# Field pairs of a recommendation tower: four of six partner chunks copied by DMA, diagonal blocks through DRAM, two banks for x1

**Trace summary.** How to read it: one execution, slowest core, us unless ns; L and a number is a source line. 1 busy time by engine, 2 the same in 40 slices (tenths; PEclk the granted TensorE clock), 3 DMA queues, 4 the chain that set the end, 5 groups by cost and what they waited for, 6 DMA issues and landing times.

```text
span 267.6 us, 3691 instructions
## 1 busy us (share of the span) xinstructions
PE 228.8 (85%) x1306; PEld 196.1 (73%) x1306; DVE 181.8 (68%) x225; ACT 165.8 (62%) x260; POOL 137.2 (51%) x130
## 2 busy tenths in 40 slices
PE   1873457977948999999899999998999999879996
PEld 1853444755736788998777889876788998669994
DVE  3499958689824989767769985776988659552200
ACT  6922034564638889426998963389898157799122
POOL 4778778787777887787778778750000000000000
PEclk9996756899995999999999999999999999999999
DMA  6996000021121001111220021212001010210000
GB/s 185 272 369 210 6 10 7 5 30 19 21 31 23 12 5 21 18 18 19 28 35 9 8 29 11 27 15 32 8 0 23 4 25 0 33 19 0 2 0 0
DMA packets 25713, 10.63 MB, mean 40 GB/s; under 512 B 21880, under 2 KB 24536, under 8 KB 25487
## 3 DMA queue, kind: packets, MB, share of 16 engines
q1 hardware_dynamic: 21663, 9.36, 14.4%
q0 software_dynamic: 4032, 1.04, 4.3%
HBM read 7.82 MB, written 0.00 MB: 29 GB/s over the span
## 4 chain that ended last, share of the span: by engine, by line
POOL 51%; PE 23%; issue 15%; ACT 7%; DMA 2%; DVE 1%; POOLq 0%; ACTq 0%
POOL emb L350 51%; PE gz_ps L478 7%; ACT gram_sb L657 3%; PE x_ps L446 2%; PE x_ps L447 2%; PE x_ps L448 2%; PE sel_ps L427 1%; ACT prod_hi L657 1%; PE gz_ps L468 1%; ACT embT L657 1%; PE gz_ps L470 1%; PE gz_ps L469 1%; DMA emb<-tbl_dram,ids_sb 1%; DMA ids_sb<-ids_dram 1%; PE sel_ps L641 1%
## 5 line engine op out<-in xcount | busy, mean ns | idle before, releaser
L350 POOL DMA_INDIRECT emb<-tbl_dram,ids_sb x126 | 137.0, 1088 | 40.9 <-issue 38.1
L827 DVE TENSOR_TENSOR prod_lo<-prod,prod_hi 128x1024 fp32r<-128x1024 f32 x48 | 58.6, 1221 | 24.0 <-ACT prod_hi L657 23.6
L657 ACT ACTIVATE prod_hi<-prod 128x1024 fp32r<-128x1024 f32 x64 | 60.4, 946 | 17.4 <-DVE prod L853 16.6
L853 DVE TENSOR_TENSOR prod<-sel_ps,base_sb 128x1024 f32<-128x1024 f32 x48 | 58.4, 1219 | 9.8 <-PE sel_ps L427 7.6
L446 PE MATMUL x_ps<-prod_hi,w_hi 128*128 128x512 f32 x96 | 40.2, 419 | 5.0 <-DVE prod_lo L827 3.4
L657 ACT ACTIVATE gram_sb<-gz_ps 128x320 f32<-128x320 f32 x64 | 42.5, 772 | 2.6 <-PE gz_ps L470 2.6
L478 PEld LDWEIGHTS gz_ps<-gram_sb,w_sb 128*128 128x128 f32 x312 | 37.1, 192 | 2.7 <-ACT gram_sb L657 1.7
L447 PE MATMUL x_ps<-prod_lo,w_hi 128*128 128x512 f32 x96 | 38.8, 404 | 0.0
L448 PE MATMUL x_ps<-prod_hi,w_lo 128*128 128x512 f32 x96 | 38.3, 399 | 0.0
L478 PE MATMUL gz_ps<-gram_sb,w_sb 128*128 128x128 f32 x312 | 37.7, 276 | 0.5 <-ACT gram_sb L657 0.5
L427 PE MATMUL sel_ps<-embT,sel_r 78*128 78x512 f32 x96 | 33.2, 430 | 2.2 <-ACT embT L657 1.1
(11 more groups left out here) (120 smaller groups left out, 313.8 us busy)
## 6 DMA issues: line engine op xcount, KB each, us to landing
w_sb<-w_dram SPq DMA_DIRECT2D x1, 2496.0 KB, 15.9
e_diag<-e_rows SPq DMA_DIRECT2D x128, 19.5 KB
emb<-tbl_dram,ids_sb POOLq DMA_INDIRECT x126, 2.4
wt_sb<-wt_dram SPq DMA_DIRECT2D x2, 512.0 KB, 16.7
gram_sb<-tables_a_dram SPq DMA_DIRECT2D x1, 640.0 KB, 4.7
gram_sb<-tables_b_dram SPq DMA_DIRECT2D x1, 640.0 KB, 7.1
prod<-w0a_dram SPq DMA_DIRECT2D x1, 448.0 KB
prod<-w0b_dram SPq DMA_DIRECT2D x1, 448.0 KB
```

The lines of the kernel that those rows point to most:

```text
L350: pool.indirect_dma_start(emb[:, tile, f * D:(f + 1) * D], None, tables[f], bass.IndirectOffsetOnAxis(ap=ids_sb[:, tile * F + f:tile * F + ...
L657: return nc.scalar.activation(o, i, ACT.Copy)
L827: return nc.vector.tensor_tensor(o, whole, hi, ALU.subtract)
L853: nc.vector.tensor_tensor(prod[:, s, :, :], sel_ps[s % 2][:, :, :], base, ALU.mult).then_inc(mult_done, 1)
```

**Starting point.**

| what | value |
| --- | --- |
| device time, median of 3 runs | 267.53 us (267.12 to 269.32) |
| profiled execution, device time / span | 269.44 us / 267.6 us |
| TensorE matmul busy | 228.8 us (85%) |
| VectorE busy | 181.8 us (68%) |
| ScalarE busy | 165.8 us (62%) |
| GpSimd busy | 137.2 us (51%), 126 lookups |
| DMA, mean over the span | 40 GB/s, 10.63 MB |
| first product on VectorE starts | 40.97 us |
| chain that ended last | lookups 51%, TensorE 23%, issue 15%, ScalarE 7% |

**Reference program.**

```python
# e: [512, 39, 16], 39 embedding tables looked up by ids; W: 0.02 * randn
e = jnp.stack([tbl_0[ids[:, 0]], ..., tbl_38[ids[:, 38]]], axis=1)
outs, x = [], e
for W in (W0, W1):                       # W0 [128, 39*39], W1 [128, 128*39]
    inter = (x[:, :, None, :] * e[:, None, :, :]).reshape(B, -1, D)
    x = jnp.einsum('bid,hi->bhd', inter, W)
    outs.append(x.sum(axis=-1))
z = jnp.concatenate(outs, axis=-1)
h = jnp.concatenate([z, dense_ctx], axis=1)            # [512, 272]
h = jnp.maximum(h @ W_top1 + b_top1, 0.0)
h = jnp.maximum(h @ W_top2 + b_top2, 0.0)
y = h @ W_top3
```

**Patch.** The 780 pairs are laid out anew. Each column now has four steps in this order: PICKED (two chunks selected by TensorE, as before), REST (14 pairs left over), and two TURNED steps of two chunks each. A turned chunk is the column's base rows rotated by a fixed number of rows, so it is copied by DMA from base_sb into prod, three transfers a chunk, and the product is made in place; REST is loaded by six transfers. The transposes and e_rows for the diagonal blocks go: the split embeddings are stored to DRAM (four transfers a column) and read back to e_diag (eight a column), with the column of ones as a 40th field. x1 alternates between two PSUM banks; z gets its own bank. Ten small-table fields of tiles 1 and 2 (four before) come from one-hot matmuls ahead of tile 0, in three batches of eight, with the one-hots made by ScalarE. The three-part split of the dense inputs moves into tile 0. Some matmuls whose results are not used are added ahead of tile 0 and in it (keep_busy).

```diff
-LATE = 4
+LATE = [SMALL, NA, NA, 4]
+LATER = [(t, f) for t in range(1, TILES) for f in range(LATE[t])]
+BATCH = 8
...
+PICKED, REST, TURNED = 0, 1, (2, 3)
+ROUND = 3 * F
+TURNS = [13, 21, 33, 45]
+BY_PE = CHUNKS - len(TURNS)
...
         @block.sync
-            def diagonals(tile):
-                for c in range(-1 if tile > 0 else 0, 0 if tile == TILES else COLS - 1):
-                    sp.wait_ge(t_free, t_count(tile, ("tr", c)))
-                    for g in range(GB):
-                        rows = slice(g * D, (g + 1) * D)
-                        sp.dma_start(e_diag[c % COLS][rows, :, :, g, 0:F].bitcast(F32),
-                                     e_rows[rows, c % 2, :, :].rearrange("p n (s f) -> p n s f", s=2),
-                                     ).then_inc(diag_in[c % COLS], 16)
+            def store_emb(tile, c):
+                if c == 0:
+                    sp.wait_ge(emb_lo_done, count(tile, PARTS, PARTS))
+                for g in range(NG):
+                    to = bass.AP(e_dram, ((tile * COLS + c) * GB * D * NG + g) * 2 * GF,
+                                 [[D * NG * 2 * GF, GB], [NG * 2 * GF, D], [1, 2 * GF]])
+                    sp.dma_start(to, emb_split[slice(c * CB + g * GB, c * CB + (g + 1) * GB), :, :]
+                                 ).then_inc(emb_stored[c], 16)
+            def diagonal(tile, c):
+                if (tile, c) == (0, 0):
+                    sp.wait_ge(diag_zero, COLS)
+                sp.wait_ge(emb_stored[c], 16 * NG * (tile + 1))
+                if tile > 0:
+                    sp.wait_ge(g_done, count(tile, SLOTS, NG * (c - COLS + 1)))
+                for k in range(GB):
+                    sp.dma_start(e_diag[c][slice(k, P, GB), k, :, :].bitcast(F32),
+                                 e_dram[tile, c, k, :, :, :]).then_inc(diag_in[c], 16)
+            def load(tile, c):
+                base = base_sb[:, c % 2, :]
+                sp.wait_ge(t_free, t_count(tile, ("base", c)))
+                for s in (REST,) + TURNED:
+                    if tile > 0 or c > 0:
+                        sp.wait_ge(lo_done, count(tile, SLOTS, STEPS * (c - 1) + s + 1))
...
+                    if s == REST:
+                        for r in (0, 32, 64):
+                            for a in range(2):
+                                at = LEFT_AT + a * LEFT
+                                sp.dma_start(rest[r:r + LEFT, a, :], base[at:at + LEFT, :]).then_inc(loaded[s], 16)
+                    else:
+                        for a in range(2):
+                            i = 2 * (s - TURNED[0]) + a
+                            o, k = TURNS[i], ROUND - TURNS[i]
+                            to = prod[:, PLACE[s], a, :]
+                            sp.dma_start(to[0:k, :], base[o:ROUND, :]).then_inc(loaded[s], 16)
+                            sp.dma_start(to[k:ROUND, :], base[0:o, :]).then_inc(loaded[s], 16)
+                            sp.dma_start(to[ROUND:P, :], base[EXTRA * i:EXTRA * (i + 1), :]).then_inc(loaded[s], 16)
+            for t in range(TILES):
+                load(t, 0)
+                store_emb(t, 0)
+                store_emb(t, 1)
+                load(t, 1)
+                diagonal(t, 0)
+                store_emb(t, 2)
+                load(t, 2)
+                diagonal(t, 1)
+                store_emb(t, 3)
+                load(t, 3)
+                diagonal(t, 2)
+                diagonal(t, 3)
...
         @block.tensor
-            def emb_rows(tile, c):
-                t_turn(tile, ("tr", c))
-                for g in range(NG):
...
             def partners(tile, n):
                 c, s = divmod(n, STEPS)
-                if tile > 0 or n >= 2:
-                    pe.wait_ge(mult_done, count(tile, SLOTS, n - 1))
+                if s != PICKED:
+                    return
+                if tile > 0 or c > 0:
+                    pe.wait_ge(mult_done, count(tile, SLOTS, n - STEPS + 1))
...
+                for a in range(BY_PE):
+                    mm = nc.tensor.matmul(sel_ps[0][:, a, :], selector(1 + a), column(c), start=True, stop=True)
                 mm.then_inc(sel_done, 1)
             def main(tile, n):
...
-                if s == 0 and (tile > 0 or c > 0):
-                    pe.wait_ge(x1_taken, count(tile, COLS, c))
+                if s == 0 and (tile > 0 or c > 1):
+                    pe.wait_ge(x1_taken, count(tile, COLS, c - 1))
                 pe.wait_ge(lo_done, count(tile, SLOTS, n + 1))
+                x1 = x1_pss[c % 2]
...
+            def keep_busy(times, n):
+                for _ in range(times):
+                    nc.tensor.matmul(sel_ps[1][:, 0, 0:n], small_a[0:KEYS_A, 0:P], small_a[0:KEYS_A, 0:n],
+                                     start=True, stop=True)
             small_first()
-            small_later()
+            spread_batch(0)
+            spread_batch(1)
+            find_batch(0)
+            spread_batch(2)
+            find_batch(1)
+            find_batch(2)
+            keep_busy(2, 512)
...
         @block.vector
             def multiply(tile, n):
                 c, s = divmod(n, STEPS)
-                dve.wait_ge(sel_done, count(tile, SLOTS, n + 1))
-                if s == 0:
+                k = tile * COLS + c
+                if s == PICKED:
+                    dve.wait_ge(sel_done, k + 1)
                     dve.wait_ge(t_free, t_count(tile, ("base", c)))
+                else:
+                    dve.wait_ge(loaded[s], 6 * 16 * (k + 1))
...
+                    other = sel_ps[0][:, :, :] if s == PICKED else prod[:, PLACE[s], :, :]
+                    base = base_sb[:, c % 2, :].unsqueeze(1).to_broadcast([P, 2, 512])
+                    nc.vector.tensor_tensor(prod[:, PLACE[s], :, :], other, base, ALU.mult).then_inc(mult_done, 1)
```

More of the change, by code:

```diff
@@ L37 @@
 SMALL = NA + NB
-LATE = 4
+LATE = [SMALL, NA, NA, 4]
+LATER = [(t, f) for t in range(1, TILES) for f in range(LATE[t])]
+BATCH = 8
+BATCHES = [LATER[i:i + BATCH] for i in range(0, len(LATER), BATCH)]
 B_ROW = 32
@@ L47 @@
 ROWS_IN_B = 80
-def base_fields():
-    extra = list(range(LEFT, LEFT + P - 3 * F))
-    return [p % 32 for p in range(96)] + [32 + (p % 7) for p in range(21)] + extra
-def pair_tables():
[L60 to L81, removed]
+SEL_ROWS = 80
@@ new lines, with turned, place @@
+MARKS = 2 + SPAN_B + 2
+BASE = [18, 28, 25, 15, 15, 16, 38, 28, 35, 29, 23, 20, 35, 11, 20, 34, 12, 14, 34, 26, 15, 30, 17, 12, 16,
[4 rows of a table added]
+ROUND = 3 * F
+TURNS = [13, 21, 33, 45]
+EXTRA = P - ROUND
+LEFT = 14
+LEFT_AT = EXTRA * len(TURNS)
+BY_PE = CHUNKS - len(TURNS)
+def turned(i):
+    return ([BASE[(p + TURNS[i]) % ROUND] for p in range(ROUND)]
+            + [BASE[EXTRA * i + q] for q in range(EXTRA)])
+def pair_tables():
+    left = [(BASE[LEFT_AT + v], BASE[LEFT_AT + LEFT + v]) for v in range(LEFT)]
+    taken, partner = {tuple(sorted(pair)) for pair in left}, [[None] * P for _ in range(BY_PE)]
+    for i in range(len(TURNS)):
+        row = turned(i)
+        for p in range(P):
+            pair = tuple(sorted((BASE[p], row[p])))
+            if pair in taken:
+                row[p] = None
+            taken.add(pair)
+        partner.append(row)
+    room = [BY_PE * BASE.count(f) for f in range(F)]
+    own = [[] for _ in range(F)]
+    def place(pair, seen):
+        for f in sorted(set(pair) - seen):
+            seen.add(f)
+            if len(own[f]) < room[f]:
+                own[f].append(pair)
+                return True
+            for other in list(own[f]):
+                if other[0] != other[1]:
+                    own[f].remove(other)
+                    if place(other, seen):
+                        own[f].append(pair)
+                        return True
+                    own[f].append(other)
+        return False
+    for i in range(F):
+        for j in range(i, F):
+            if (i, j) not in taken:
+                assert place((i, j), set())
+    for c in range(BY_PE):
+        for p in range(P):
+            f = BASE[p]
+            if own[f]:
+                i, j = own[f].pop()
+                partner[c][p] = i + j - f
+    assert not any(own)
@@ L82, in pair_tables, with pieces @@
     return partner, left
 def t_uses(first):
-    uses = [("emb", 0), ("base", 0)] if first else [("tr", -1), ("emb", 0), ("base", 0), ("xT", -2)]
+    uses = [("emb", 0), ("base", 0)] if first else [("emb", 0), ("base", 0), ("xT", -2)]
     for c in range(COLS - 1):
-        uses += [("base", c + 1)] + ([] if first and c == 0 else [("xT", c - 1)]) + [("tr", c)]
+        uses += [("base", c + 1)] + ([] if first and c == 0 else [("xT", c - 1)])
     return uses
-T_FIRST, T_LATER, T_END = t_uses(True), t_uses(False), [("tr", -1), ("xT", -2), ("xT", -1)]
+def pieces(batch):
+    out = []
+    for k, (t, f) in enumerate(batch):
+        if out and out[-1][0] == t:
+            out[-1][3] += 1
+        else:
+            out.append([t, f, k, 1])
+    return out
@@ L95, with gathered @@
+def gathered(tile):
```

(127 more changed lines are left out.)

297 lines of the change are left out of this document (153 added, 144 removed), and 4 rows, old and new, of the table BASE.

**Outcome.** The kernel now needs 63.4% more time.

The changed kernel takes 438.53 us in the median of four runs (436.27 to 441.10), against 268.35 us for the kernel before in the same comparison: 1.634 times the time (95% interval 1.628 to 1.641). The forecast was 256.5 us. The profiled execution took 440.14 us, its span is 438.1 us.

What follows compares the result with a forecast made beforehand. The prediction took the end to be set by the last lookup plus a tile bound mainly by TensorE. TensorE's gain, lookups, small-table work and first copies summed as 267.5 - 15 - 2 + 3 + 3 = 256.5 us, range 247 to 269.

Steps and rivals of the forecast that it cites:

- The step that failed: Partner copies by DMA: 1.2 MB a column at 157 KB a us takes 7.6 us of some 11 us, so it fits.
- The way to the other side: Copies and 30 issues a column on one queue don't keep up, 1.5 us or more a column, near 280 us; slower 0.15.
- The gain of TensorE, 15 us: Matmuls and transposes removed: 1.45 us a column, 23 us over sixteen; VectorE and ScalarE take back about a third, leaving 15 us.
- its own first step: From 180 us on nothing waits for a lookup; the end is the last lookup plus a tile bound mainly by TensorE.
- the forecast had 3 us: First copies of each tile wait for their base rows: about 3 us added, all tiles together.
- The lookups, 16.7 us earlier: Twelve of 126 lookups go, at 1.39 us each with the gap: 16.7 us earlier, so no later tile should wait.
- The gain of 2 us: What the prediction counted off the kernel's time for the twelve lookups fewer: 2 us.
- Ahead of tile 0, 3 us: More small-table work ahead of tile 0 was to add about 3 us.

**Why the prediction was wrong.**

**Main cause: the issues on one queue.** The change asks SyncE for 30 transfers a column in place of 8, and each holds its queue for 0.59 to 0.77 us whatever its bytes, so a column takes 22.4 us in place of 12.4, and the kernel 438.5 us in place of 268.4. With each chunk copied in one piece instead of three (and REST in two instead of six), 18 issues a column with more bytes, 438.5 us came down to 287.0; with all 30 issues and an eighth of the copied bytes it stayed at 439.8; and 22 transfers a column that feed nothing, put into the kernel before, raised it from 268.2 to 388.9. With the diagonal blocks of a column stored and loaded in one transfer each as well, eight issues a column, the kernel took 274.1 us: of the 170 us that the change lost, 164 were gone.

**The step that failed** is the one that priced the copies by the rate of the w1 load, 1.2 MB at 157 KB a us or 7.6 us a column, and from that said they fit. The bytes were not what they cost. The 30 issues were counted, but only as a rival without a price for each. The price was to be had: the trace of the kernel before has 128 issues on the same queue with a median of 600 ns, and 30 x 0.6 = 18 us is already more than a column. An estimate from that line is 41 + 16 x 18 + 28 = 357 us (first product, columns, and the 28 us that the kernel before took behind its columns, from about 240 to 267.6). The way to the other side that the prediction named, copies and issues that don't keep up, was the right one; its time of near 280 us was 160 us short, because "1.5 us a column" was not worked out from anything.

The Trainium skill ("DMA: Bandwidth & Descriptors", section "Issuing engines are not separate DMA queues") says that issuing from several engines saves only sequencer time, "which is usually small relative to the DMA itself". Here it was not small enough: a load of a diagonal block took 0.59 us to issue and 2.1 us to land (medians), and thirty such issues a column were the limit while the hardware queue used 26% of the DMA engines. Moving 12 of the 30 to ScalarE saved 76 us (362.2 us), but that engine then pays for them: it stood 46.6 us ahead of rounding products with nothing in the profile to wait for but its own issues.

**The gain of TensorE, 15 us:** the work did go (1212 matmuls, 1306 before), but the time didn't follow, and this is a second step that failed. The prediction counted 1.45 us for each of sixteen columns, though by its own first step the end is set by the last lookup and the tile behind it, which has four columns. With eight issues a column, where the lookups lead the chain again, the stretch from the last lookup's start to the end took 272.1 - 181.9 = 90.2 us, and in the kernel before 267.6 - 177.4 = 90.2 us as well. In these two stretches (kernel before, then eight issues; us, then busy time of PE, PEld, DVE, ACT and POOL, clock, DMA share, GB/s) TensorE had only 4.5 us less to do, and VectorE as much as before:

```profile
177.40:267.60 90.20, 83.10 (x528) 73.47 (x527) 49.48 (x59) 59.22 (x98) 0.94 (x1) 1.00 0.08 12
181.90:272.10 90.20, 78.56 (x477) 68.00 (x477) 49.40 (x56) 54.36 (x88) 0.95 (x1) 0.96 0.23 79
```

So some 4.5 of the 15 us at most could have shown there. That they didn't is open: the trace shows a round trip at the start of the last tile that the kernel before doesn't have, and no run separates what it takes.

```profile
190.75 0.61 ACT base_sb L752
191.37 0.56 SPq L409
191.98 2.86 DMA rest<-base_sb
194.90 0.57 issue
195.47 1.23 DVE prod_lo L936
```

Base rows are ready at 191.36 us, the copy of them has landed at 194.84 us. VectorE had a product from PSUM and a split to make in these 3.5 us and stood idle for the copy for 0.76 us. Over all tiles it stood 5.5 us for copies with eight issues a column, where the forecast had 3 us. With an eighth of the copied bytes the time was 272.8 us, so the length of the landing is not the point.

**The lookups, 16.7 us earlier:** in the changed kernel the last one starts at 153.4 us (177.4 before), more than forecast, but nothing waits for it. With eight issues a column, where it matters, it starts at 181.9 us: twelve lookups fewer were paid back by longer ones (1274 ns on the mean, 1088 before). The copies' traffic is not the reason, as an eighth of the bytes left 1276 ns; the timeline points to VectorE's products in place, which read both operands from SBUF: 19 lookups that ended 0.82 us behind such a product took 18 us more than 0.94 us each, and in the kernel before there are none. No run isolated this. The gain of 2 us counted for them was small, but its sign depended on a cost that wasn't seen.

**Ahead of tile 0, 3 us:** ScalarE copies the first base rows at 45.0 us, at 40.3 us in the kernel before: 4.7 us. With eight issues a column it was 41.6 us, and there, as in the kernel before, the lookups lead the chain at that time, so the term was not on the path.

**What is not a cause:** the granted clock was 0.77 on the mean (0.95 before), 0.50 (all of it at 1.2 GHz) from 80 to 100 us, and the matmuls of high parts with high weights took 596 and 560 ns on the mean in their two groups, 419 before. Over the whole span TensorE waited 88.5 us for late products before the first of these groups alone, and with eight issues a column the clock was back at 0.92 while TensorE's program stayed the same. The kernel before with 22 more issues a column, whose TensorE program is that of before, had 0.81. The low clock came with the waiting, and TensorE has 13% of the changed kernel's chain.

**What to carry to other kernels.**

Before work is moved to DMA, count the transfers, multiply by what one issue takes on that queue in the trace, and compare with the period of the loop; only then look at bytes. A transfer that is cut into pieces for a rotation, for replicas or for diagonal blocks pays for each piece. When an operand moves from PSUM to SBUF, look at who else is working at the time: here the lookups of another engine became longer. And a saving counts only in the columns that lie on the path: here four of sixteen lay behind the last lookup.

**What the runs showed of the hardware.**

An issue of a plain transfer took, in the median, 0.74 us for 11 rows of 2 KB, 0.77 us for 72 to 104 rows with 2 KB or with 256 bytes of each, 0.59 us for 16 rows of 1280 bytes from DRAM and 0.60 us for 128 rows, with 48 bytes of each or with 2 KB, all on SyncE, and on ScalarE 0.62 us for the same loads from DRAM and 0.71 us for the stores to it. None of these follows the bytes.

A lookup took GpSimd 0.94 us at the least. Beside VectorE instructions with two SBUF operands, many ended only 0.82 us after the end of one, and then took up to 2.58 us with eight issues a column and 1.97 us in the kernel before. The Trainium skill ("SBUF — State Buffer", section "Who interferes with whom") says that a VectorE instruction with two SBUF inputs contends with a GpSimd instruction that reads SBUF, and that one with at most one SBUF input outside the two-port modes does not. The trace agrees with both: 2.57 us for a lookup that ran beside a subtraction and an in-place product, 0.94 us for one beside the product from PSUM. A lookup that began just ahead of an in-place product took 0.94 us as well.
